# Local attention with the softmax's maximum as a bias and its sum accumulated by ScalarE

## The diff under test

The maximum, times -8, becomes a bias (`neg_max`), and ScalarE computes the exponential of each of the 16 heads straight from the PSUM bank, with the sum of the head accumulated in the same instruction. The subtraction (`diff`) and the sum (`den`, piece DN) leave VectorE; the reciprocal moves into piece NP. The score banks are free for the next tile after the exponential, where they were free after the subtraction. The four lists and the sharing of the banks are new.

```diff
-TENSOR_ORDER = [("X", 2), ("PX0", -2), ("TQ0", 0), ("Q0", 2), ("T1", -1), ("S", 0), ("O0", -2), ("K0", 2), ("T0", -1),
-                ("O1", -2), ("PX1", -1), ("TQ1", 1), ("Q1", 2), ("TK0", 1), ("TK1", 1), ("K1", 2)]
-SCALAR_ORDER = [("Q0", 1), ("RN", 0), ("K0", 1), ("T0", -2), ("E", -1), ("PX1", -2), ("TQ1", 0), ("TK0", 0), ("Q1", 1),
-                ("TK1", 0), ("X", 2), ("K1", 1), ("TQ0", 0), ("PX0", -2), ("T1", -1)]
-VECTOR_ORDER = [("ROT1", 1), ("DN", -1), ("NP", -1), ("ROT2", 1), ("SUM2", 1), ("SUM3", 1), ("ROT3", 1), ("ROT0", 2), ("S", 0),
-                ("SUM1", 2), ("SUM0", 2), ("O1", -2)]
-POOL_ORDER = [("ROT2", 0), ("CL", 0), ("ROT3", 0), ("RN", 0), ("U1", 0), ("U0", 0), ("ROT0", 1), ("KP", 1), ("ROT1", 1)]
+TENSOR_ORDER = [("TQ0", 0), ("X", 2), ("TK0", 0), ("K1", 1), ("T1", -1), ("T0", -1), ("TK1", 0), ("PX1", -1), ("Q1", 2),
+                ("Q0", 2), ("S", 0), ("PX0", -1), ("K0", 2), ("O0", -1), ("O1", -1), ("TQ1", 1)]
+SCALAR_ORDER = [("T0", -2), ("RN", 0), ("Q0", 1), ("PX1", -2), ("Q1", 1), ("PX0", -2), ("K0", 1), ("E", -1), ("TQ1", 0),
+                ("TQ0", 0), ("X", 2), ("TK0", 0), ("T1", -1), ("K1", 1), ("TK1", 0)]
+VECTOR_ORDER = [("S", -1), ("ROT1", 1), ("SUM1", 1), ("ROT2", 1), ("O1", -2), ("NP", -1), ("SUM2", 1), ("SUM3", 1),
+                ("ROT3", 1), ("SUM0", 2), ("ROT0", 2)]
+POOL_ORDER = [("U0", 1), ("ROT3", 1), ("ROT0", 2), ("U1", 1), ("ROT1", 2), ("ROT2", 2), ("CL", 2), ("KP", 2), ("RN", 2)]
...
-BANK_OF = {"X": 0, "TK0": 0, "Q0": 0,
-           "Q1": 1, "T0": 1, "T1": 1,
-           "K1": 2, "O0": 2, "TQ1": 2,
-           "TK1": 3, "K0": 3, "TQ0": 3,
+BANK_OF = {"T1": 0, "Q1": 0, "TQ0": 0,
+           "X": 1, "T0": 1,
+           "TK1": 2, "Q0": 2, "TK0": 2, "O0": 2,
+           "TQ1": 3, "K0": 3, "K1": 3,
            "PX0": 4, "PX1": 4}
...
@@ TensorE, piece S
-                        pe.wait_ge(diff_done, n + 1)
+                        pe.wait_ge(exp_done, n + 1)
...
@@ VectorE, piece S and what follows
-                        dve.tensor_tensor(diff[:].rearrange("p j h k -> p h j k"), scores,
-                                          row_max[:].rearrange("p h (j x) -> p h j x", x=1).broadcast_to([P, 2, PAIRS, 2 * WINDOW]),
-                                          ALU.subtract).then_inc(diff_done, 1)
-                    elif piece == "DN":
+                        dve.tensor_scalar(neg_max[:], row_max[:], -QK_SCALE, None, ALU.mult).then_inc(neg_done, 1)
+                    elif piece == "NP":
                         dve.wait_ge(exp_done, n + 2)
-                        at_least(dve, weights_done, n)
-                        dve.tensor_reduce(den[:], prob[:].rearrange("p j h k -> p (j h) k"), AX.X, ALU.add).then_inc(den_done, 1)
-                        dve.wait_ge(den_done, n + 1)
                         dve.reciprocal(rden[:], den[:]).then_inc(rden_done, 1)
-                    elif piece == "NP":
...
@@ ScalarE, piece E
-                        act.wait_ge(diff_done, n + 2)
+                        act.wait_ge(neg_done, n + 1)
                         at_least(act, weights_done, n)
-                        act.activation(prob[:].rearrange("p j h k -> p (j h k)"), diff[:].rearrange("p j h k -> p (j h k)"), ACT.Exp, scale=QK_SCALE).then_inc(exp_done, 1)
+                        for h in range(2):
+                            for j in range(PAIRS):
+                                last = act.activation(prob[:, j, h, :], scores[:, h, j, :], ACT.Exp, scale=QK_SCALE, bias=neg_max[:, h, j:j + 1],
+                                                      accum_out=den[:, 2 * j + h:2 * j + h + 1])
+                        last.then_inc(exp_done, 1)
```

More of the change, by code:

```diff
@@ L1295, in local_phase @@
         row_max = m.sb("lo_row_max", [P, 2, PAIRS])
-        diff = m.sb("lo_diff", [P, PAIRS, 2, 2 * WINDOW])
+        neg_max = m.sb("lo_neg_max", [P, 2, PAIRS])
         prob = m.sb("lo_prob", [P, PAIRS, 2, 2 * WINDOW])
@@ L1336, in local_phase @@
         filled, freed = [S(f"filled{k}") for k in range(5)], [S(f"freed{k}") for k in range(5)]
-        xT_done, kprev_done, scored, max_done, diff_done, exp_done = (S(x) for x in ("xT_done", "kprev_done", "scored", "max_done", "diff_done", "exp_done"))
+        xT_done, kprev_done, scored, max_done, neg_done, exp_done = (S(x) for x in ("xT_done", "kprev_done", "scored", "max_done", "neg_done", "exp_done"))
         squared, rot_parts, sumsq_done, rot_done = ([S(f"{x}{k}") for k in range(4)] for x in ("squared", "rot_parts", "sumsq_done", "rot_done"))
@@ L1341, in local_phase @@
         probT_done, pxT_done = ([S(f"{x}{k}") for k in range(2)] for x in ("probT_done", "pxT_done"))
-        den_done, rden_done, weights_done, first_half = S("den_done"), S("rden_done"), S("weights_done"), S("first_half")
+        rden_done, weights_done, first_half = S("rden_done"), S("weights_done"), S("first_half")
         mid_done, out_done = S("mid_done"), S("out_done")
@@ L1687, in _ @@
                         if c == LAST_CYCLE:
-                            pe.wait_ge(diff_done, (l + 1) * ALL_TILES + 1)
+                            pe.wait_ge(exp_done, (l + 1) * ALL_TILES + 1)
                             flip(l, 0)
@@ L1704, in _ @@
                 dve.wait_ge(loaded, 80)
-                dve.sem_inc(diff_done, 1)
                 dve.sem_inc(mid_done, 1)
```

## What the kernel has to compute

```python
DEPTH = 6; HEADS = 16; DIM_HEAD = 64; WINDOW = 32; QK_SCALE = 8.0
def local_attention(q, k, v):          # every window of 32 queries sees 64 keys
    bk2, bv2 = (look(bk), look(bv))
    ...
    sim = jnp.einsum('bhwie,bhwje->bhwij', bq, bk2) * QK_SCALE
    sim = jnp.where(mask, -jnp.finfo(sim.dtype).max, sim)
    attn = jax.nn.softmax(sim, -1)
    out = jnp.einsum('bhwij,bhwje->bhwie', attn, bv2)
...
for i in range(DEPTH):
    x = attn_layer(shift_tokens(x), Wqkv[i], q_scale[i], k_scale[i], Wo[i]) + x
    x = ffn_layer(shift_tokens(x), ln_g[i], ln_b[i], W1[i], b1[i], W2[i], b2[i]) + x
```

## Baseline

| what | value |
|---|---|
| time, median of 2 runs | 5688.15 us (5685.6 to 5690.69) |
| the profiled execution: time, span | 5686.19 us, 5684.3 us |
| granted TensorE clock, mean | 0.975 of full speed |
| TensorE busy (matmul) | 5279.9 us, 93% |
| VectorE busy | 4252.1 us, 75% |
| ScalarE busy | 3282.0 us, 58% |
| GpSimd busy | 2473.8 us, 44% |
| the exponential of local attention, ScalarE, 128x1024, 192 times | 203.3 us, 1059 ns each |
| local attention and feed-forward, first to last score product | 2221.8 to 5578.7 us |

### One profiled run, no edit

The page is one execution under the profiler, slowest core; times in us unless marked ns, Lnnn a source line. Parts: engine busy times, 40 slices in busy tenths (PEclk is TensorE's granted clock), DMA queues, the critical chain, the costliest instruction groups (busy, mean ns, idle before and its releaser), DMA issues. The chain is left out here.

```text
span 5684.3 us, 170154 instructions
## 1 busy us (share of the span) xinstructions
PE 5279.9 (93%) x66624; PEld 3587.7 (63%) x66624; DVE 4252.1 (75%) x7628; ACT 3282.0 (58%) x5529; POOL 2473.8 (44%) x3168
## 2 busy tenths in 40 slices
PE   5999999995999997999899989998999899989998
PEld 3777777772222224777577757775777577756776
DVE  5555555556888884887688858885888588858885
ACT  3555555552888884665366636663666366636663
POOL 2000000005111114775477647763777377737773
PEclk9999999996999998999999999999999999999999
DMA  1000000000000001111111111111111111111111
GB/s 33 2 2 2 2 2 2 2 2 3 1 1 1 1 1 49 25 25 26 40 26 24 23 42 25 25 24 41 23 25 27 40 23 25 26 39 24 25 25 33
DMA packets 271615, 111.66 MB, mean 20 GB/s; under 512 B 147950, under 2 KB 267628, under 8 KB 269932
## 3 DMA queue, kind: packets, MB, share of 16 engines
q1 hardware_dynamic: 270828, 100.80, 7.6%
HBM read 23.02 MB, written 2.10 MB: 4 GB/s over the span
## 5 line engine op out<-in xcount | busy, mean ns | idle before, releaser
L1506 POOL TENSOR_TENSOR lo_rot<-lo_by_cos,lo_by_sin 128x512 f32<-128x512 f32 x768 | 971.3, 1275 | 257.0 <-DVE lo_by_sin L1734 229.4
L1593 PE MATMUL lo_ps<-lo_wqk,lo_xT 128*128 128x512 f32 x1536 | 811.7, 614 | 18.2 <-ACTq L1842 18.2
L1846 ACT ACTIVATE lo_square<-lo_ps 128x512 f32<-128x512 f32 x768 | 459.1, 599 | 607.6 <-PE lo_ps L1593 477.5
L1640 PE MATMUL lo_ps<-lo_wvo,lo_pxT 128*128 128x128 f32 x6144 | 771.1, 279 | 16.3 <-ACT lo_pxT L1877 7.2
L1640 PEld LDWEIGHTS lo_ps<-lo_wvo,lo_pxT 128*128 128x128 f32 x6144 | 718.1, 192 | 37.7 <-issue 18.2
L1532 POOL TENSOR_TENSOR lo_unit<-lo_rot,lo_rnorm 128x1024 f32<-128x1024 f32 x384 | 722.8, 1903 | 15.6 <-POOL lo_rnorm L1523 0.9
L1113 DVE TENSOR_REDUCE fa_row_max<-fa_ps 128x1 f32<-128x512 f32 x1024 | 648.6, 685 | 105.1 <-PE fa_ps L1042 96.3
L1732 DVE TENSOR_TENSOR lo_by_cos<-lo_ps,lo_tables 128x512 f32<-128x512 f32 x768 | 527.7, 687 | 228.7 <-ACT lo_square L1846 184.7
L1147 ACT ACTIVATE fa_prob<-fa_ps 128x1024 f32<-128x1024 f32 x512 | 509.7, 1025 | 118.1 <-PE fa_ps L1052 73.5
L1741 DVE TENSOR_REDUCE lo_sumsq<-lo_square 128x8 f32<-128x512 f32 x768 | 489.9, 679 | 65.5 <-DVE lo_by_sin L1734 45.2
L1598 PE MATMUL lo_ps<-ident,lo_unit 128*128 128x128 f32 x3072 | 464.4, 285 | 71.0 <-POOL lo_unit L1532 67.4
(11 more groups left out here) (175 smaller groups left out, 9489.4 us busy)
## 6 DMA issues: line engine op xcount, KB each, us to landing
lo_xb<-lo_rows SPq DMA_DIRECT2D x1152, 32.0 KB
lo_xb<-lo_rows SPq DMA_DIRECT2D x768, 16.0 KB
lo_wqk<-in_Wqk SPq DMA_DIRECT2D x6, 1024.0 KB, 5.0
lo_rows<-y_in SPq DMA_DIRECT2D x192, 32.0 KB, 1.7
ff_xs<-y_mid SPq DMA_DIRECT2D x48, 128.0 KB
lo_rows<-y_in SPq DMA_DIRECT2D x192, 28.0 KB, 1.8
ff_xs<-y_mid SPq DMA_DIRECT2D x48, 112.0 KB
lo_wvT<-in_WvT SPq DMA_DIRECT2D x6, 512.0 KB, 6.1
```

The lines of the kernel that those rows point to most:

```text
L1506: pool.tensor_tensor(rot[:, c].rearrange("p h d -> p (h d)"), by_cos[:, c % 2], by_sin[:, c % 2], ALU.add).then_inc(rot_done[c], 1)
L1593: last = pe.matmul(bank_of(piece), xT[par][:], wqk[:, col:col + 512], start=True, stop=True)
L1640: last = pe.matmul(bank_of("O0")[:, 0:P], pxT[:, g, h, j, :], wvo[:, g, h, j, :], start=(k == 0), stop=(k == 4 * QUAD - 1))
L1846: act.activation(square[:, c % 2], bank, ACT.Square).then_inc(squared[c], 1)
```

## Measured

Slower: a run takes 5.2% more time than it did.

The changed kernel takes 5981.48 us (5979.63 to 5983.32, 2 runs) against 5688.15 us: the ratio is 1.052, with a 95% interval of 1.0504 to 1.0537. It is slower by 293 us. The granted clock is as before, 0.976 of full speed, and every instruction count of TensorE is the same.

The account below looks back on a forecast made before the run. The prediction took TensorE and an equally full ScalarE, tied by four banks, to bound the local phases: a step of 15.15 us, 0.6 us more times 192 tiles, about 120 us, gives 5808 us, range 5680 to 5960.

Parts of the forecast that it names:

- The direction: Whole kernel: slower, with chance 0.52 of slower by over 2%, 0.42 within 2%, 0.06 faster by over 2%.
- TensorE set the step before: Six local attention phases: TensorE, busy 128.05 of 130 us, sets the step of 14.53 us a tile.
- The price of an exponential with its sum: ScalarE, local phases: 0.30 us for each 128x64 exponential with accumulator read, 4.8 us for sixteen.
- ScalarE's load: ScalarE, each local tile: busy time rises from 9.3 to 13.0 us, 14.6 with gaps, as full as TensorE.
- the gaps behind its nine copies: ScalarE, each local tile: nine copies wait for their own end, 0.18 us each, 1.6 us more.
- The ends of the layers: Ramps of each layer: taken as unchanged.
- the waiting, put at 0.6 us a tile: Local phases: two full engines tied by four banks give a step of 15.15 us, 0.6 us more.
- The conversion to time: Local phases to whole kernel: 0.6 us more a step, times 192 tiles, about 120 us.
- The passes that VectorE lost: VectorE, local phases: subtraction and sum were off the path that sets the end; removing them alone buys nearly nothing.

## Looking back

### Why the prediction missed

The prediction was 5808 us, slower by 120, in a range of 5680 to 5960. The direction held; the time, 5981 us, lies above the range, and the loss is 2.4 times what was forecast.

**The main cause.** The new lists and banks chain the engines into a ring that turns once a tile, from the turning of the weights through projections and scores, maximum, exponentials and weights back to the next tile's weights, and one turn took 16.4 us, against the 14.3 us of TensorE's own work that set the step of 14.5 before. Sum of the turn in the changed kernel: 7.3 us from the weights' turning to the maximum, 2.55 for maximum and bias, 4.64 for the sixteen exponentials, 1.90 for reciprocal and weights. With one exponential of 1 us (bias and sums left out) and an unblocked bias in the same lists the turn was still 15.40 us and the kernel took 5829 us: 140 us of the loss stay with the lists and banks, and 153 us come from the two longer links that the new softmax put in. This is one way to split a loss whose parts don't add up: the new softmax in the old lists took 6201 us, the old softmax in the new lists 6079, both more than the change.

**What was right.** TensorE set the step before, with 128.05 of 130 us busy. The price of an exponential with its sum, 0.30 us estimated from the wider pair in the causal phase, was good: sixteen took 4.64 us, 0.29 each, where 4.8 were forecast. So was ScalarE's load, forecast as 13.0 us busy and 14.6 with the gaps behind its nine copies: it was busy for 13.2 us a tile, and idle for 1.5 us right behind these copies. The ends of the layers moved as little as assumed, 1.8 us each.

**The step that failed: the waiting, put at 0.6 us a tile.** The prediction called ScalarE, with 14.6 us, as full as TensorE, and from two full engines tied by four banks it guessed a step of 15.15 us, 0.6 above that of before; no row stood for the 0.6. The step rose by 1.9 us, to 16.39, and ScalarE's load did not set it: with its copies of the applied weights halved, 0.86 us a tile less, the step stayed at 16.39 us, and the kernel took 5970 us instead of the 5815 that a full ScalarE would have given. What binds is the length of a chain, not the sum of an engine. The diff shows the pieces that can lengthen it: five stand between T1 and S in TensorE's new list (none did in the old one), four between the maximum and the weights' multiplication in VectorE's, and seven ahead of the exponentials in ScalarE's. Which of them lie on the longest chain is harder to read. Of the forecasts that were then made from a chain read in the trace of the changed kernel, three missed by some 390 us and more (new softmax in the old lists, old softmax in the new lists, scores moved forward), and the one for the unblocked bias by 113; those for the halved copies, for the short exponential, and for the short exponential and unblocked bias together came within 50 us.

The conversion to time hid a part of this error: 192 times the rise of 1.86 us would be 357 us, and the kernel lost 293. Over whole layers the mean distance between successive maxima rose by 1.65 us only, from 14.55 to 16.20; a layer has 31 of these distances, and the ends of the layers gave back some 2 us each.

**A term that was left out: the bias.** The multiplication of 128x16 by -8 was not priced. It takes 0.17 us when nothing is in its way, and its median was 1.25 us: in this kernel it lasts until the GpSimd instruction that is running ends. In one cycle of the changed kernel it runs from 3683.98 to 3685.23, and GpSimd's two sums of the rotary embedding, 2.50 us together, from 3682.71 to 3685.21:

```profile
3683.98 1.25 DVE L1746 TENSOR_SCALAR lo_neg_max<-lo_row_max 128x16 f32<-128x16 f32 x1
```

```profile
3682.71 2.50 POOL L1506 TENSOR_TENSOR lo_rot<-lo_by_cos,lo_by_sin 128x512 f32<-128x512 f32 x2
```

Made by a reduction, beside the same GpSimd work, it took 0.17 us each time, and the kernel 5898 us. The Trainium skill states this in "SBUF — State Buffer", section "Who interferes with whom": a VectorE instruction in a mode that uses both port pairs, as `tensor_scalar` can be, and a GpSimd instruction hold the shared pair exclusively, and whichever comes second is blocked until the first ends, while `tensor_reduce` never contends on trn2. The traces agree on both, with 1.25 against 0.17 us. Only 0.64 us a tile came back, because the exponentials then waited for the piece ahead of them in ScalarE's list.

**The passes that VectorE lost.** The prediction gave nothing for the subtraction and the sum that leave VectorE. In the old lists nothing here tested it; in the new lists the sum's 1.22 us does lie in the turn: with the old softmax there the step was 16.74 us, and TensorE stood for 1.40 us in each before the weights, which wait for the sum.

**What stays open.** That a third set of lists could hold the new softmax near ScalarE's own 14.6 us was not shown; the one repair tried, scores ahead of two projections, took 6369 us. How much of the lists' part is due to the new order and how much to the new sharing of the banks was not run either.

### What to carry to other kernels

When a kernel runs fixed lists on in-order engines, price a change twice: each engine's load, and each closed chain from a piece to the same piece of the next tile, with every piece that stands in a queue on the way counted in full; the largest of these is the least that the step can be. A long instruction sequence is not only its own time: all that stands behind it in its engine's queue, and every bank that those pieces free, comes later: with the new softmax in the old lists TensorE stood for 2.19 us a tile behind one such copy. Whether it helps to put what frees a bank ahead of the long sequence was not tried here. Before calling a repair an improvement, look at what the waiting engine would wait for next: here every link that was shortened gave back less than its length.

### What the runs showed of the hardware beside

The exponentials of 128x64 start every 0.29 us, though one is recorded with 0.30 to 0.42 us and its accumulator read with 0.19 to 0.31, both growing along a row of sixteen: mean duration times count (352 + 246 ns, 16 times, 9.6 us) is twice the 4.64 us that they took, so the spacing is to be read and not the duration.

The multiplication of the weights, which reads two tensors in SBUF, took 1.22 us in the changed kernel, and 1.57 us (median) in the run with one short exponential and the unblocked bias. There it began at 3685.16, while a sum by GpSimd ran from 3684.37 to 3685.65:

```profile
3684.37 1.28 POOL L1507 TENSOR_TENSOR lo_rot<-lo_by_cos,lo_by_sin 128x512 f32<-128x512 f32 x1 [0.15 <-DVE lo_by_sin L1734]
```

The Trainium skill, "SBUF — State Buffer", section "Who interferes with whom", says that a VectorE instruction with two inputs in SBUF contends with a GpSimd instruction that reads SBUF. The trace agrees, with 0.35 us a tile.
